# Pairwise feature products in a recommender tower: sums of 16 tiles at a time, one of eight products through ScalarE

**Profiler page.** The page is one execution under the profiler, slowest core; times in us unless marked ns, Lnnn a source line. Parts: engine busy times, 40 slices in busy tenths (PEclk is TensorE's granted clock), DMA queues, the critical chain, the costliest instruction groups (busy, mean ns, idle before and its releaser), DMA issues.

```text
span 1331.8 us, 16649 instructions
## 1 busy us (share of the span) xinstructions
PE 1284.0 (96%) x6864; PEld 456.6 (34%) x6864; DVE 902.3 (68%) x783; ACT 166.2 (12%) x217; POOL 604.7 (45%) x646
## 2 busy tenths in 40 slices
PE   0699999999999999999999999999999999999999
PEld 0233333333333333333343333333334333333333
DVE  0377777777527788778715878877761777888870
ACT  0111102001111101000121110100121110100101
POOL 7777777777777771666622660466500000000000
PEclk9899999999999999999999999999999999999999
DMA  5122222222212221222201221222210111111100
GB/s 170 42 60 74 75 74 74 74 60 75 59 43 74 75 74 55 70 71 72 66 14 42 79 63 49 61 70 71 70 32 16 49 48 48 48 48 48 33 0 1
DMA packets 37795, 77.34 MB, mean 58 GB/s; under 512 B 14404, under 2 KB 14404, under 8 KB 37576
## 3 DMA queue, kind: packets, MB, share of 16 engines
q1 hardware_dynamic: 17232, 55.26, 13.0%
q0 software_dynamic: 20480, 21.01, 6.9%
q10 hardware_dynamic: 8, 0.01, 0.0%
HBM read 76.22 MB, written 0.01 MB: 57 GB/s over the span
## 4 chain that ended last, share of the span: by engine, by line
PE 93%; POOL 4%; issue 1%; DMA 0%; ACT 0%
PE t_ps L351 50%; PE z_ps L365 27%; PE t_ps L378 6%; POOL rows L211 4%; PE x_ps L331 3%; PE t_ps L390 2%; PE t_ps L345 1%; PE t_ps L346 1%; PE t_ps L381 1%; PE t_ps L352 1%; PE t_ps L398 1%; DMA rows<-tbl,ids_sb 0%; DMA ids_sb<-ids 0%; ACT z_last L249 0%; ACT y_sb L265 0%
## 5 line engine op out<-in xcount | busy, mean ns | idle before, releaser
L314 DVE TENSOR_TENSOR product<-t_ps,q 128x1024 f32<-128x1024 f32 x760 | 878.9, 1216 | 297.8 <-PE t_ps L352 297.8
L211 POOL DMA_INDIRECT rows<-tbl,ids_sb x640 | 604.1, 944 | 355.9 <-issue 185.6
L352 PE MATMUL t_ps<-q,w 64*128 64x512 f32 x1520 | 713.6, 608 | 0.0
L351 PE MATMUL t_ps<-q,w 64*128 64x512 f32 x1520 | 713.0, 607 | 0.0
L351 PEld LDWEIGHTS t_ps<-q,w 64*128 64x128 f32 x1520 | 262.7, 187 | 395.1 <-DVE product L314 199.9
L365 PE MATMUL z_ps<-product,ones 128*32 128x512 f32 x3120 | 378.3, 599 | 0.0
L352 PEld LDWEIGHTS t_ps<-q,w 64*128 64x128 f32 x1520 | 262.7, 187 | 0.0
L365 PEld LDWEIGHTS z_ps<-product,ones 128*32 128x32 f32 x3120 | 82.0, 109 | 267.7 <-DVE product L314 143.4
L231 ACT COPY q<-x_ps 128x512 f32<-128x512 f32 x80 | 46.8, 585 | 662.1 <-PE x_ps L331 662.1
L331 PE MATMUL x_ps<-ident,rows 128*128 128x128 f32 x320 | 54.6, 295 | 44.8 <-DMA rows<-tbl,ids_sb 44.8
L314 DVE TENSOR_TENSOR product<-t_ps,own_q 128x1024 f32<-128x1024 f32 x20 | 24.5, 1224 | 93.7 <-PE t_ps L346 93.3
(11 more groups left out here) (21 smaller groups left out, 89.6 us busy)
## 6 DMA issues: line engine op xcount, KB each, us to landing
w<-w_steps SPq DMA_DIRECT2D x100, 512.0 KB, 3.4
rows<-tbl,ids_sb POOLq DMA_INDIRECT x640, 2.4
w_sb<-w SPq DMA_DIRECT2D x1, 1792.0 KB, 10.7
w_sb<-w SPq DMA_DIRECT2D x1, 512.0 KB, 11.3
ids_sb<-ids SPq DMA_DIRECT2D x1, 240.0 KB, 8.9
z_last<-dense_t SPq DMA_DIRECT2D x1, 128.0 KB, 8.7
ids_sb<-ids SPq DMA_DIRECT2D x1, 80.0 KB, 2.1
y<-y_sb ACTq DMA_DIRECT2D x4, 2.0 KB
```

The lines of the kernel that those rows point to most:

```text
L211: nc.gpsimd.indirect_dma_start(rows[:, s, t, h * E:(h + 1) * E], None, tables[2 * k + h], bass.IndirectOffsetOnAxis(idx, axis=0)).then_inc ...
L314: nc.vector.tensor_tensor(product[:, i % R_SLOTS, :, :], t_ps[:, SLOT_OF[c, n] % T_SLOTS, :, :], by, ALU.mult)\
L351: nc.tensor.matmul(out[:, 0, :], ws[0:64, 0:P], x[0:64], start=True, stop=True)
L352: last = nc.tensor.matmul(out[:, 1, :], ws[64:128, 0:P], x[64:128], start=True, stop=True)
```

**Old kernel.**

| what | value |
|---|---|
| median time | 1333.71 us |
| profiled execution: its time, its span | 1333.64 us, 1331.8 us |
| TensorE (PE) busy | 1284.0 us, 96% of the span |
| VectorE (DVE) busy | 902.3 us, 68% |
| ScalarE (ACT) busy | 166.2 us, 12% |
| share of the chain that ended last: PE | 93% |
| of it multiplies on 64 rows (L351), sums (L365) | 50%, 27% |
| granted TensorE clock, mean of the run | 0.997 |
| from one pass to the next among multiplies (64.57 to 65.00 us) | 0.43 us |

**Task.**

```python
e = jnp.stack([tbl_0[ids[:, 0]], ..., tbl_39[ids[:, 39]]], axis=1)   # 2048 x 40 x 64, f32
p, q = e[:, rowidx], e[:, colidx]                                    # 780 pairs
z = jnp.einsum('bie,fie,bif->bi', p, param, q)                       # param: 64 x 780 x 64
h = jnp.concatenate([z, dense_ctx], axis=1)                          # 780 + 16
h = jnp.maximum(h @ W_top1 + b_top1, 0.0)                            # 796 -> 512
h = jnp.maximum(h @ W_top2 + b_top2, 0.0)                            # 512 -> 256
y = h @ W_top3                                                       # 256 -> 1
```

**Change tried.**

`GROUP` becomes 8, and `product` has 12 slots where it had 8; to make room, `h2` and `y_sb` now lie in parts of `z`. Of each eight steps the one with n % 8 == 5 is set aside: ScalarE copies its PSUM slot to its product slot, and VectorE multiplies it there, in place, behind step n + 2. The copy, and no longer that product, frees the PSUM slot. The transpositions and layers stay at the steps where they were.

```diff
-GROUP, LAG = 4, 2
+GROUP, LAG = 8, 2
...
-G_SLOTS, W_SLOTS, T_SLOTS, R_SLOTS = 10, 4, 3, 8
+G_SLOTS, W_SLOTS, T_SLOTS, R_SLOTS = 10, 4, 3, 12
...
+def set_aside(c, n):
+    return n % GROUP == 5 and n + 2 < NS and STEPS[n][1] is not None
+DVE_ORDER, MADE, ASIDE = [], {}, {}
+def _dve_order():
+    for c in range(CHUNKS):
+        for n in range(NS):
+            if set_aside(c, n):
+                ASIDE[c, n] = len(ASIDE) + 1
+            else:
+                DVE_ORDER.append((c, n))
+            if n >= 2 and set_aside(c, n - 2):
+                DVE_ORDER.append((c, n - 2))
+    for i, key in enumerate(DVE_ORDER):
+        MADE[key] = i + 1
...
-                made += 1
-                take((c, n), SLOT_OF, ("product", made))
+                who = ("copy", ASIDE[c, n]) if set_aside(c, n) else ("product", MADE[c, n])
+                take((c, n), SLOT_OF, who)
...
-        h2 = sb("h2", [P, H2 // P, B])
-        y_sb = sb("y_sb", [1, B])
+        h2, y_sb = z[:, 0:2, :], z[0:1, 2, :]
...
+            def copy_products(c, n):
+                i = c * NS + n
+                if i >= R_SLOTS:
+                    act.wait_ge(summed, i - R_SLOTS + 1)
+                act.wait_ge(t_ready, i + 1)
+                nc.scalar.copy(product[:, i % R_SLOTS, :, :], t_ps[:, SLOT_OF[c, n] % T_SLOTS, :, :])\
+                  .then_inc(copied, 1)
...
-                    for d in range(KP // 4):
-                        if n == FIRST[4 * d + 3]:
-                            own_pairs(c, d)
...
+                    if set_aside(c, n):
+                        copy_products(c, n)
+                    for d in range(KP // 4):
+                        if n == FIRST[4 * d + 3]:
+                            own_pairs(c, d)
...
-            for c in range(CHUNKS):
-                for n in range(NS):
-                    i = c * NS + n
-                    k, m = STEPS[n]
+            for c, n in DVE_ORDER:
+                i = c * NS + n
+                k, m = STEPS[n]
+                out = product[:, i % R_SLOTS, :, :]
+                if set_aside(c, n):
+                    dve.wait_ge(copied, ASIDE[c, n])
+                    t = out
+                else:
                     if i >= R_SLOTS:
                         dve.wait_ge(summed, i - R_SLOTS + 1)
                     dve.wait_ge(t_ready, i + 1)
...
+                    t = t_ps[:, SLOT_OF[c, n] % T_SLOTS, :, :]
+                at = q_place(c, k)
+                by = own_q[:, :, :] if m is None else q[:, at:at + 1, :].to_broadcast([P, 2, B])
+                nc.vector.tensor_tensor(out, t, by, ALU.mult).then_inc(product_ready, 1)
...
-                    pe.wait_ge(product_ready if who == "product" else layer_sb, count)
+                    pe.wait_ge({"product": product_ready, "copy": copied, "layer": layer_sb}[who], count)
...
-                    pe.wait_ge(product_ready, i + 1)
+                    pe.wait_ge(product_ready, MADE[c, n])
```

More of the change, by code:

```diff
@@ L78, in transposes_before @@
     return out
+def set_aside(c, n):
[12 more added lines that the diff above has]
+        MADE[key] = i + 1
+_dve_order()
 SLOT_OF, PIECE_SLOT, FREED = {}, {}, []
 def _slots():
-    made = 0
     def take(key, table, freed):
@@ L158, in build @@
         product_ready = sem("product_ready")
+        copied = sem("copied")
         summed = sem("summed")
@@ L235, in own_pairs @@
                 if c + d > 0:
-                    act.wait_ge(product_ready, (c * NS + OWN[d - 1] if d else (c - 1) * NS + OWN[-1]) + 1)
+                    act.wait_ge(product_ready, MADE[(c, OWN[d - 1]) if d else (c - 1, OWN[-1])])
                 at = q_place(c, 4 * d)
@@ L245, in keep_z @@
                 act.wait_ge(summed, c * NS + min((blk + 1) * ZT // 2, NS))
+                if blk == 2 and c > 0:
+                    act.wait_ge(y_out, c * 16)
                 if blk < NZ - 1:
@@ L262, in store @@
                 act.wait_ge(layer_ps, (c + 1) * PIECES)
-                if c > 0:
-                    act.wait_ge(y_out, c * 16)
-                nc.scalar.copy(y_sb[:], piece_bank(c, PIECES - 1)[0:1, :]).then_inc(layer_sb, 1)
+                nc.scalar.copy(y_sb, piece_bank(c, PIECES - 1)[0:1, :]).then_inc(layer_sb, 1)
                 act.wait_ge(layer_sb, (c + 1) * PIECES)
-                act.dma_start(y[:, c * B:(c + 1) * B], y_sb[:]).then_inc(y_out, 16)
+                act.dma_start(y[:, c * B:(c + 1) * B], y_sb).then_inc(y_out, 16)
             for c in range(CHUNKS):
```

**Effect.** New time over old: 1.0041, so close to no change.

The changed kernel takes 1339.44 us (median of 7 runs, 1337.81 to 1340.16) against 1333.71 us (7 runs, 1333.58 to 1333.94): a ratio of 1.0041, 95% interval 1.0029 to 1.0052. It is slower by 5.7 us. The profiled execution took 1340.16 us, its span is 1337.1 us.

A forecast was written before the change was run, and what follows sets the result against it. TensorE was taken to bound the middle of the run. Fewer multiply-sum changes (-32 us), moved transpositions (+11) and PSUM waits (+17) gave -4 us, about -2 with the start-up: 1332 us, range 1322 to 1343.

The forecast's parts named there:

- its upper end: Bare phases: ScalarE's PSUM reads cost VectorE 0.1 us a step, adding 11 us, giving 1343 us; slower had chance 0.29.
- What bounds the middle of the run: Middle of the run: TensorE, busy almost without a break, sets the pace; only changes to its own sequence's length count.
- The steps of the sum: Whole run: 96 fewer multiply-sum changes -32 us, transpositions moved to mid-phase +11, waits in bare phases +17: -4 us.
- one wait of 0.5 us at the sixth step: Phases without a transposition: TensorE's sixth step waits for VectorE's third product to free its PSUM slot; some 35 phases, 17 us.
- 0.15 us of signalling: Sixth step of a phase: added to the gap between third product done (4.72 us) and TensorE ready (4.39 us).
- The step that failed: Start-up, where table rows set the pace: a few changes there bring nothing, turning -4 us into about -2 us.
- VectorE's reads of PSUM beside ScalarE: VectorE's multiplies: could cost 0.1 us a step more, 0.3 us in each of 35 bare phases, 11 us.

**Why the prediction was wrong.**

The prediction was 1332 us, 2 us under the kernel before, in a range of 1322 to 1343; measured were 1339.44 us, in the range but slower by 5.7 us. That the range held this time is luck: its upper end stood for VectorE's reads of PSUM being slowed by ScalarE's, which did not happen.

**The main cause.** One product of eight is now made by VectorE in place, from a copy that ScalarE put into SBUF. This multiply, with both inputs in SBUF, holds up GpSimd's row lookups. In chunk 0, the first 512 samples, the lookups run without a pause and were only some 2 us ahead of TensorE at its end. The multiply makes 19 of them longer, the last row of that stretch comes 7.7 us later, TensorE waits 2.27 and 2.76 us for rows, and its granted clock falls to 0.83 and 0.69 in the windows of 10 and 11 us around and behind these waits. With the in-place multiplies of chunk 0 cut to one column of 512, and nothing else changed, the kernel took 1329.37 us, 10.1 us less. With the copies and in-place multiplies alone, sums as before, it took 1342.87 us.

**What bounds the middle of the run: right, but taken for the whole.** The prediction let TensorE's own sequence set the pace, with short waits for VectorE. That holds for chunks 1 to 3, where TensorE waits for no rows. With chunk 0 left as it was and only the later chunks changed, the kernel took 1328.61 us against 1333.66, 5.05 us less.

**The steps of the sum: nearly right.** A phase is the eight steps from one sum block to the next. One with a transposition in it was put at 0.12 us under the old time and measured 0.14 under; a bare one at 0.17 us over and measured 0.16 over. The latter came out in part by luck. The prediction had one wait of 0.5 us at the sixth step, with 0.15 us of signalling for which it shows no row. Measured are two waits, 0.12 us at the fifth step and 0.17 at the sixth, each with 0.10 us on the pass behind it, 0.49 in all. In the bare phase from 1215.21 us on, the third product ends at 1223.52 us and the sixth step starts at 1223.57, so 0.05 us lie between them.

What the changed kernel would do without the hold-up was put at -2 us and measured as -4.3 (1329.37 against 1333.66). In chunks 1 to 3, 48 phases with a transposition and 24 bare ones give -2.9 us at the measured rates, of the 5.05 us that these chunks bring; where the other 2 us come from was not followed further.

**The step that failed** is the term put at nothing: "a few changes in the start-up, where rows from the tables set the pace, bring nothing", with no price on the in-place multiply outside VectorE. It took the start-up for over once TensorE ran without gaps. In the trace before, the 256th lookup starts at 321.65 us and its rows are used at 326.01: the rows are close to setting the limit until the end of chunk 0, and the slack of some 2 us was not looked for. The term measured 10.1 us, of which 9.0 lie in the stretch of the two late waits. What the prediction did weigh, VectorE's reads of PSUM beside ScalarE, cost nothing measurable: multiplies from PSUM take 1215 ns where they overlap one of ScalarE's product copies and 1217 elsewhere.

**The account.** Three differences between runs lead from the kernel before to the changed one; they add up to the measured loss by construction (5.8 against 5.7 us, as the kernel before was measured twice, 1333.66 and 1333.71). Changing chunks 1 to 3 brings 5.05 us. Chunk 0 in groups of eight with its in-place multiplies cut costs 0.76 us (1329.37 less 1328.61), which is within the spread of these runs. The in-place multiplies of chunk 0 in full cost 10.07 us (1339.44 less 1329.37). Of these, 1.0 us is there by 103 us and only in part explained. For the 9.0 us between 281 and 340 us, the two waits are 5.0 us against one of 0.8 with the multiplies cut: 4.2 us. The rest is laid to the slower clock, by an estimate: 17% of 10 us and 31% of 11 us are at most 5.1 us. No run took the clock apart from the waits.

The Trainium skill, "SBUF — State Buffer", section "Who interferes with whom", says that a VectorE instruction with two SBUF inputs contends with a GpSimd instruction that reads SBUF, and that one with at most one SBUF input outside the 2-port modes does not. The trace agrees: 19 of 21 in-place multiplies met a lengthened lookup, up to 331 us, the other two ended within 0.13 us of a lookup's start, and no lookup beside multiplies from PSUM alone was longer. That the second read port is what both want was not separated here from the multiply being in place.

**What to carry to other kernels.**

Moving an operand of VectorE from PSUM to SBUF can slow an engine that the change never names: compare the mean time of GpSimd's instructions before and after, and ask which stretch has no slack for it. An engine at 96% busy over the run does not bound every stretch; for each producer that runs without a pause, compare the time of its last delivery with the time of its use. A gain that is real in the later stages can be kept by leaving out the stage that another engine bounds: here chunk 0 as before and the rest changed was the fastest kernel that does the whole work, 1328.61 us.

**What the runs showed of the hardware.**

- An in-place float32 multiply of 128x1024 in VectorE with both inputs in SBUF takes as long as one that reads PSUM (1215 and 1217 ns), but made 19 lookups of GpSimd longer by 7.7 us in all, 0.4 us on average. A lookup that starts inside the multiply is longer by what is left of it less 0.13 us (0.48 us longer with 0.61 us left, at 139.40 us); one that runs already when the multiply starts is not.
- A cut multiply of 128x2 with both inputs in SBUF, 0.15 us long, lengthened no lookup: their mean up to 340 us was 945 ns.
- TensorE's granted clock fell with standstills of 2.27 and 2.76 us (0.83 and 0.69) and of 2.90 us (0.83). It stayed at 1.00 after one of 0.79 us at 324.79 us in the kernel with the cut multiplies, and also after one of 2.27 us at 85.11 us in the kernel with sums of 8 tiles and in-place multiplies.
- ScalarE's copy of 128x1024 from PSUM takes 1012 ns and delayed neither VectorE (1215 ns for its multiplies beside such copies, 1217 for the others) nor GpSimd (lookups of 945 ns beside the copies, with the in-place multiplies cut).
